# Layer 0 of a four-layer graph network: the steps behind both hops are run slab by slab, between the units of the next slab's matmuls

## The diff under test

`dense_sum` takes an object `follow`. With it, ScalarE copies a finished slab into one buffer of 512 columns, and the steps of that slab's quad follow at once: TensorE's share is put into its program behind units 0, 1, 2, 4 and 5 of the next slab, VectorE's and ScalarE's between their steps of the slabs, and the stores behind the fourth unit load of the slab after that. Behind the last slab the steps of the last quad run alone. `Propagate` is the object of hop 1 and also splits the result for hop 2, into a second array of parts; `LeaveL0` is that of hop 2. Each has one set of buffers where the function before had one (hop 1) or two lanes (the layer's end). The accumulator in SBUF, `propagate_nodes`, the second `split_nodes` and `leave_l0` are gone.

```diff
-def dense_sum(core, k, name, parts, acc, weights=None):
+def dense_sum(core, k, name, parts, acc, weights=None, follow=None):
@@ -769,8 +771,12 @@
         owners = core.sb(ctx, f"{name}_owners", [SLOTS, 2, SLAB], F16)
         sums = [core.ps(ctx, f"{name}_dense{h}", [P, SLAB]) for h in range(2)]
         totals = [core.ps(ctx, f"{name}_totals{h}", [P, SLAB]) for h in range(2)] if weights is not None else None
-        slot_ps = core.ps(ctx, f"{name}_slot_ps", [P, SLOTS])
-        turned_ps = core.ps(ctx, f"{name}_slot_turned", [P, D + 1])
+        if follow is None:
+            slot_ps = core.ps(ctx, f"{name}_slot_ps", [P, SLOTS])
+            turned_ps = core.ps(ctx, f"{name}_slot_turned", [P, D + 1])
+        else:
+            follow.allocate(ctx)
+            slot_ps, turned_ps = follow.slot_ps, follow.slot_turned
         loaded = [core.sem(f"{name}_unit_loaded{r}") for r in range(UNIT_RING)]
         slots_loaded = core.sem(f"{name}_slots_loaded")
         used = core.sem(f"{name}_unit_used")
@@ -797,10 +803,23 @@
                     sp.dma_start(units[:, u % UNIT_RING, 0:n_blocks, 0:b - a, :],
                                  k.adjacency[:, bass.ds(s * BLOCK, n_blocks), a:b, :]
                                  ).then_inc(loaded[u % UNIT_RING], 16)
-            with sp.Fori(0, FULL_SLABS) as s:
-                load(s, BLOCK)
-            load(FULL_SLABS, last_blocks)
+                    if follow is not None and u == UNIT_RING - 1 and not (isinstance(s, int) and s < 2):
+                        follow.store(sp, s - 2)
+            if follow is None:
+                with sp.Fori(0, FULL_SLABS) as s:
+                    load(s, BLOCK)
+                load(FULL_SLABS, last_blocks)
+            else:
+                follow.load_weights(sp)
+                load(0, BLOCK)
+                load(1, BLOCK)
+                with sp.Fori(2, FULL_SLABS) as s:
+                    load(s, BLOCK)
+                load(FULL_SLABS, last_blocks)
+                follow.store(sp, FULL_SLABS - 1)
+                follow.store(sp, FULL_SLABS)
+                follow.store_end(sp)
         @block.tensor
         def _(pe):
@@ -810,6 +829,8 @@
                 return nc.tensor.matmul(totals[h][at:at + 32, 0:n], weights[:, t, :], edges,
                                         start=t < 4, stop=t + 4 >= SRC_TILES and (close or t % 4 > 0))
+            if follow is not None:
+                follow.prepare_tensor(pe)
             pe.wait_ge(slots_loaded, 16)
             for t in range(SRC_TILES):
                 for part in range(3):
@@ -822,7 +843,10 @@
             def slab(s, h, n_blocks, turn_slots=False):
                 n = n_blocks * BLOCK * TARGETS
-                pe.wait_ge(drained, s + 1)
+                if follow is None:
+                    pe.wait_ge(drained, s + 1)
+                elif not (isinstance(s, int) and s < 2):
+                    follow.A.wait(pe, s - 2, follow.drains)
                 for u in range(UNITS):
                     r = u % UNIT_RING
                     pe.wait_ge(loaded[r], s * (16 * UNITS // UNIT_RING) + 16 * (u // UNIT_RING + 1))
@@ -836,6 +860,8 @@
                         for t in range(UNIT_EDGES[u], UNIT_EDGES[u + 1]):
                             mm = add_total(h, n, t, units[:, r, 0:n_blocks, t - UNIT_EDGES[u], :])
                     mm.then_inc(used, 1)
+                    if follow is not None and not (isinstance(s, int) and s == 0):
+                        follow.tensor(pe, u, s - 1)
                 if turn_slots:
                     pe.wait_ge(slot_copied, 1)
                     pe.wait_ge(owned, 1)
@@ -860,6 +886,9 @@
                 for h in range(2):
                     slab(i * 2 + h, h, BLOCK)
             slab(FULL_SLABS, 0, last_blocks)
+            if follow is not None:
+                for u in range(UNITS):
+                    follow.tensor(pe, u, FULL_SLABS)
         @block.scalar
         def _(act):
@@ -873,11 +902,20 @@
             def drain(s, h, n):
                 act.wait_ge(summed, s + 1)
+                if follow is not None:
+                    follow.T.wait_before(act, s, 1)
+                    nc.scalar.copy(follow.features[:, 0:n], sums[h][:, 0:n]).then_inc(follow.A.sem, 1)
+                    if weights is not None:
+                        nc.scalar.copy(follow.counts[:, 0:n], totals[h][:, 0:n]).then_inc(follow.A.sem, 1)
+                    follow.scalar(act, s)
+                    return
                 last = nc.scalar.copy(acc[:, 0, bass.ds(s * SLAB, n)], sums[h][:, 0:n])
                 if weights is not None:
                     last = nc.scalar.copy(acc[:, 1, bass.ds(s * SLAB, n)], totals[h][:, 0:n])
                 last.then_inc(drained, 1)
+            if follow is not None:
+                follow.prepare_scalar(act)
             with act.Fori(0, FULL_SLABS // 2) as i:
                 for h in range(2):
                     drain(i * 2 + h, h, SLAB)
@@ -887,6 +925,8 @@
         def _(dve):
             nc.vector.memset(ones[:], 1.0)
             nc.vector.memset(slot_weights[:], 0.0)
+            if follow is not None:
+                follow.prepare_vector(dve)
             def own(s, h):
@@ -913,14 +953,26 @@
             if weights is not None:
                 dve.wait_ge(slot_split, 5)
                 nc.vector.tensor_copy(slot_weights[:, 0:3], slot_parts[:, :, D]).then_inc(slot_split, 1)
-            with dve.Fori(1, FULL_SLABS // 2) as i:
-                for h in range(2):
-                    own(i * 2 + h, h)
-            own(FULL_SLABS, 0)
+            if follow is None:
+                with dve.Fori(1, FULL_SLABS // 2) as i:
+                    for h in range(2):
+                        own(i * 2 + h, h)
+                own(FULL_SLABS, 0)
+            else:
+                with dve.Fori(1, FULL_SLABS // 2) as i:
+                    for h in range(2):
+                        own(i * 2 + h, h)
+                        follow.vector(dve, i * 2 + h - 2)
+                own(FULL_SLABS, 0)
+                for s in range(FULL_SLABS - 2, FULL_SLABS + 1):
+                    follow.vector(dve, s)
         @block.gpsimd
         def _(pool):
-            nc.gpsimd.memset(acc[:, :, NODES_PAD:], 0.0)
+            if follow is None:
+                nc.gpsimd.memset(acc[:, :, NODES_PAD:], 0.0)
+            else:
+                follow.transfers(pool)
 LANES = range(2)
@@ -971,57 +1023,96 @@
     return dram[bass.ds(i * (QUAD * P), QUAD * P), :].rearrange("(t p) f -> p t f", p=P)
-def propagate_nodes(core, k, acc):
...
+class Propagate:
+    drains = 1
+    def __init__(self, core, k, parts):
+        self.core, self.nc, self.k, self.parts = core, core.nc, k, parts
+    def allocate(self, ctx):
+        core = self.core
+        self.features = core.sb(ctx, "hop_features", [P, QUAD * P])
+        self.weighted = core.sb(ctx, "hop_weighted", [P, QUAD, D])
+        self.rest = core.sb(ctx, "hop_rest", [P, QUAD, D])
+        self.c_acc = core.sb(ctx, "hop_c_acc", [P, TILES])
+        self.c_self = core.sb(ctx, "hop_c_self", [P, TILES])
+        self.nodes = core.ps(ctx, "hop_nodes", [P, QUAD, D])
+        self.slot_ps = core.ps(ctx, "hop_slot_ps", [P, SLOTS])
+        self.slot_turned = core.ps(ctx, "hop_slot_turned", [P, D + 1])
+        self.coeff = core.sem("hop_coefficients")
+        self.A = Steps(core, "hop_scalar", 3)
+        self.T = Steps(core, "hop_tensor", 1)
+        self.V = Steps(core, "hop_vector", 5)
...
+    def tensor(self, pe, u, i):
+        if u == 0:
+            self.A.wait(pe, i, 1)
+            self.V.wait_before(pe, i, 1)
+            for t in range(QUAD):
+                mm = self.nc.tensor.transpose(self.nodes[:, t, :], self.features[:, t * P:(t + 1) * P],
+                                              self.k.ident[:])
+            mm.then_inc(self.T.sem, 1)
+    def of_quad(self, i):
+        count = SRC_TILES - (QUADS - 1) * QUAD if isinstance(i, int) and i == QUADS - 1 else QUAD
+        return bass.ds(i * QUAD, count), count
+    def scalar(self, act, i):
+        nc = self.nc
+        at, n = self.of_quad(i)
+        self.V.wait(act, i, 3)
+        nc.scalar.copy(self.parts[:, at, 0, :], self.k.scaled[:, at, :]).then_inc(self.A.sem, 1)
+        self.V.wait(act, i, 4)
+        nc.scalar.copy(self.parts[:, at, 1, :], self.rest[:, 0:n, :]).then_inc(self.A.sem, 1)
+    def vector(self, dve, i):
+        nc, A, T, V = self.nc, self.A, self.T, self.V
+        at, n = self.of_quad(i)
+        scaled = self.k.scaled[:, at, :]
+        T.wait(dve, i, 1)
+        nc.vector.tensor_tensor(self.weighted[:, 0:n, :], self.nodes[:, 0:n, :], wide(self.c_acc[:, at], D),
+                                ALU.mult).then_inc(V.sem, 1)
+        nc.vector.tensor_tensor(scaled, scaled, wide(self.c_self[:, at], D), ALU.mult).then_inc(V.sem, 1)
+        V.wait(dve, i, 2)
+        nc.vector.tensor_tensor(scaled, scaled, self.weighted[:, 0:n, :], ALU.add).then_inc(V.sem, 1)
+        A.wait(dve, i, 2)
```

(185 more changed lines are left out.)

121 lines of the change are left out of this document (13 added, 108 removed).

## The computation

```python
def _appnp(x, edge_index):            # K = 2, ALPHA = 0.5
    ...
    dinv = jnp.where(deg > 0, jax.lax.rsqrt(deg), 0.0)
    norm = dinv[src] * ew * dinv[dst]
    h = x
    for _ in range(K):
        msg = norm[:, None] * x[src]
        agg = jax.ops.segment_sum(msg, dst, num_segments=n)
        x = (1.0 - ALPHA) * agg + ALPHA * h
    return x

# layer 0
x = jax.nn.relu(_appnp(x, edge_index))
x = x @ w1.T + b1
x = x @ w2.T + b2
# layer 1 (attention) begins with
h = jnp.matmul(x, weight).reshape(n, HEADS, OUT_CH)

x = _layernorm(x + _L0_gnn_ref(x, edge_index, ...))
```

## Baseline

| what | value |
|---|---|
| median of 3 runs | 5497.72 us (5495.27 to 5498.1) |
| profiled execution: time, span | 5497.85 us, 5496.2 us |
| PE (TensorE) busy | 3526.7 us, 64% |
| DVE (VectorE) busy | 2870.3 us, 52% |
| ACT (ScalarE) busy | 2232.2 us, 41% |
| POOL (GpSimd) busy | 1791.4 us, 33% |
| matmuls of L833 in both hops of layer 0 | 782.5 us in 3822 instructions |
| mean rate of all DMA engines | 127 GB/s |

### Its profile

The page is one execution under the profiler, slowest core; times in us unless marked ns, Lnnn a source line. Parts: engine busy times, 40 slices in busy tenths (PEclk is TensorE's granted clock), DMA queues, the critical chain, the costliest instruction groups (busy, mean ns, idle before and its releaser), DMA issues. The chain is left out here.

```text
span 5496.2 us, 85560 instructions
## 1 busy us (share of the span) xinstructions
PE 3526.7 (64%) x17964; PEld 2126.5 (39%) x17965; DVE 2870.3 (52%) x9217; ACT 2232.2 (41%) x4798; POOL 1791.4 (33%) x1946
## 2 busy tenths in 40 slices
PE   3555555699699863576666642999664455555553
PEld 1222211344344452465566641333332333333333
DVE  8777777100300032455565556000255788888886
ACT  5888887100100012455555532000112455556553
POOL 2011010000000004777777710000005777777740
PEclk8667776899799855555555555999867788888885
DMA  2222222566366413444444302555326666666642
GB/s 100 90 92 92 93 90 95 152 199 197 98 196 196 135 39 73 79 79 79 79 78 79 79 16 83 162 167 172 96 89 185 200 199 201 201 200 201 199 133 73
DMA packets 792785, 696.16 MB, mean 127 GB/s; under 512 B 188237, under 2 KB 733265, under 8 KB 792194
## 3 DMA queue, kind: packets, MB, share of 16 engines
q1 hardware_dynamic: 719793, 511.29, 32.2%
q0 software_dynamic: 72912, 183.94, 12.7%
HBM read 582.33 MB, written 112.61 MB: 126 GB/s over the span
## 5 line engine op out<-in xcount | busy, mean ns | idle before, releaser
L1597 POOL DMA_INDIRECT l_rows<-l_table,l_index x1664 | 1644.3, 988 | 630.0 <-issue 489.3
L833 PE MATMUL hop_dense<-hop_units,l_parts 128*128 128x512 f16 (+1 forms) x3822 | 782.5, 367 | 2.3 <-DMA hop_units<-adjacency 1.5
L1739 PE MATMUL l_sums<-l_hot,l_message 128*128 128x128 f32 x3328 | 630.2, 360 | 235.8 <-DVE l_message L1774 131.3
L663 PE MATMUL adj_count_ps<-adj_pair,adj_pick 128*128 128x392 f16 x1616 | 507.2, 453 | 380.8 <-ACT adj_count_ps L692 350.5
L1739 PEld LDWEIGHTS l_sums<-l_hot,l_message 128*128 128x128 f32 x3328 | 567.7, 263 | 335.7 <-issue 262.2
L1826 DVE TENSOR_TENSOR l_acc<-l_acc,l_sums 128x128 f32 x1664 | 450.4, 284 | 180.4 <-PE l_sums L1739 121.8
L833 PEld LDWEIGHTS hop_dense<-hop_units,l_parts 128*128 128x128 bf16 x3822 | 361.4, 98 | 419.4 <-DMA hop_units<-adjacency 1.9
L559 DVE TENSOR_SCALAR adj_pair<-adj_iota,adj_now 128x392 f16<-128x392 f16 x1616 | 509.9, 316 | 0.0
L557 DVE TENSOR_SCALAR adj_pick<-adj_iota,adj_now 128x128 f16<-128x128 f16 x1616 | 400.8, 248 | 195.9 <-PE adj_count_ps L663 181.8
L663 PEld LDWEIGHTS adj_count_ps<-adj_pair,adj_pick 128*128 128x128 f16 x1616 | 177.0, 110 | 708.0 <-issue 589.1
L1667 ACT ACTIVATE l_hot<-iota,local_dst 128x128 f32<-128x128 f32 x1248 | 397.0, 388 | 120.5 <-PE l_sums L1739 116.2
(11 more groups left out here) (383 smaller groups left out, 4107.8 us busy)
## 6 DMA issues: line engine op xcount, KB each, us to landing
hop_units<-adjacency SPq DMA_DIRECT2D x168, 768.0 KB, 4.6
l_target<-l_dst_table SPq DMA_DIRECT2D x832, 96.0 KB
adjacency<-adj_stage SPq DMA_DIRECT2D x98, 784.0 KB, 3.3
l_units<-adjacency SPq DMA_DIRECT2D x84, 768.0 KB, 4.4
l_local_all<-local_rows SPq DMA_DIRECT2D x416, 128.0 KB
l_rows<-l_table,l_index POOLq DMA_INDIRECT x1664
hop_units<-adjacency SPq DMA_DIRECT2D x24, 896.0 KB, 5.0
l_target<-l_dst_table SPq DMA_DIRECT2D x832, 2.0 KB
```

What stands on the lines that cost most here:

```text
L663: nc.tensor.matmul(count_ps[:, bass.ds(bank_at, PAIRED)], pick[:, r, :], pair[:, r, :], start=False, stop=False, skip_group_check=True).th ...
L833: mm = nc.tensor.matmul(sums[h][:, 0:n], parts[:, t, part, :], edges, start=first and part == 0, stop=False)
L1597: nc.gpsimd.indirect_dma_start(out=rows[:, r, c, :], out_offset=None, in_=table, in_offset=bass.IndirectOffsetOnAxis(ap=index[:, r * GROUP ...
L1739: mm = nc.tensor.matmul(sums[h][:, 0, c, :], message[:, h, c, :], hot[:, h, c, :], start=True, stop=True)
```

## Measured

New time over old: 0.9719, so faster.

| what | before | after |
|---|---|---|
| median | 5497.91 us (5495.27 to 5501.27, 4 runs) | 5343.3 us (5341.23 to 5346.81, 4 runs) |
| ratio | | 0.9719, 95% interval 0.9702 to 0.9736 |
| profiled span | 5496.2 us | 5341.5 us |
| PE busy | 3526.7 us | 3497.5 us |
| DVE busy | 2870.3 us | 2868.4 us |

The account below looks back on a forecast made before the run. The prediction took TensorE to bound the slab stages and summed -257 + 74 + 8 + 31 + 8 + 2 = -134 us, so 5364 us, range 5342 to 5395.

Parts of the forecast that it names:

- stretches behind the hops, taken away: After hops 1 and 2: chains of short steps at a clock of 0.53 to 0.55, 61 and 196 us, removed: -257 us.
- steps of 11 quads in hop 2: Hop 2: TensorE work of the layer's end between slab matmuls, about 6.7 us a quad with switching, +74 us.
- transposes in hop 1: Hop 1: only transposes join the slabs' matmuls, 0.7 us each time, +8 us in all.
- the last two quads of the layer's end: Behind hop 2's last full slab: two exposed quads, 40 us less 9 us of short-slab matmuls, +31 us.
- the last quad of hop 1: End of hop 1: last quad exposed, from VectorE and ScalarE work over 13 quads and handovers, about +8 us.
- weight loads ahead of hop 2: Before hop 2: the layer's weight loads cost +2 us.
- The chains fit behind a slab: In the hops: a slab takes some 33 us with the other engines nearly idle, so their chains fit behind it.
- TensorE's time comes back: Hop 2: the moved steps cost TensorE time, 6.0 us a quad if the clock stays high, 74 us over 11 quads.
- 0.7 us for switching: Hop 2: allowance per quad for switching, raising 6.0 us to about 6.7 us.
- Hop 1's term: Hop 1: its transposes, 0.7 us each time, were to add 8 us.
- The exposed ends: Ends of both hops and weight loads: 31 us for two quads, 8 us for hop 1's last, 2 us for loads.
- The way to a slower kernel: Both hops: waits between units drop TensorE's clock to 0.55, adding some 600 us, about 5960 us; chance of slower 0.03.

## Review

### Why the prediction was right, and where its terms were off

The measured time lies 1.3 us inside the lower end of the range (5342 to 5395 us). Cut at the same events in both traces, the terms are:

| term | forecast, us | measured, us |
|---|---|---|
| stretches behind the hops, taken away | -257 | -259.6 |
| steps of 11 quads in hop 2 | +74 | +60.2 |
| transposes in hop 1 | +8 | +2.2 |
| the last two quads of the layer's end | +31 | +33.0 |
| the last quad of hop 1 | +8 | +3.9 |
| weight loads ahead of hop 2 | +2 | +4.0 |
| sum | -134 | -156.3 |

The stretches are 65.5 and 199.7 us, less the 5.6 us from the issue of the slot load (hop 2's first load) to hop 2's first matmul, which the forecast did not count either.

**The main cause.** Behind hop 1 TensorE had stood idle for 52 of 65.5 us and behind hop 2 for 74 of 199.7 us, in chains of short steps, and what it did there ran for the most part at the low clock. The change takes both away, as it runs these steps inside the hops, between the units of the next slab's dense matmuls. After hop 1 the stretch of 65.5 us became 13.5 us and 2.2 us more in the hop; after hop 2 the 199.7 us became 24.1 us and 69.1 us more in the hop. By TensorE's busy time in those stretches and hops: its idle time fell by 101 us (43 around hop 1, 58 around hop 2) and the time of its matmuls by 55 us (7 and 48), as the same f32 products run at a granted clock of 0.99 to 1.00 instead of 0.52 to 0.55. That is 156 us; the span fell by 154.7. (The page shows only 29 us less busy time of TensorE in the whole kernel, since matmuls of later stages took longer in the run after, those of `l_seen` against `l_pick` in f32 343 us for 323, without moving the end.) With only hop 2's half made, the kernel took 5396.0 us against 5497.4 us before, so that half is worth 101 us and the other, by difference, 53 us.

**"The chains fit behind a slab" held, and it is what the gain hangs on.** The prediction let VectorE's and ScalarE's steps run under the slab's dense matmuls at no cost. TensorE's idle time in hop 2 went from 2.3 to 4.8 us, and its only waits for such a step, 1.2 and 1.8 us, are in the short last slab. With the same five steps of TensorE behind a single unit of each slab of hop 2, so that it waits for the others in between, the kernel took 5496.9 us against 5497.4 us before: 91 us of waiting and 62 us of slower matmuls took back as much as both hops had gained.

**"TensorE's time comes back" held; its size was too large.** The prediction gave a quad of the layer's end 6.0 us at the high clock and 0.7 us for switching, 74 us for 11 quads. It costs 5.47 us, 60 us for 11: four transposes displace 0.44 us of dense matmuls instead of 0.5, the linear step 3.22 instead of 3.5, the product for layer 1 0.93 instead of 1.0, and the 0.7 us for switching, which no trace of before had shown, was not there: a full slab takes 37.85 us instead of 32.38 us, which is the 5.47 us of the steps and nothing more. With the transposes and that product issued twice, a slab took 2.23 us more again, the work added, except where the clock fell behind the linear step (five slabs, 1.7 us each). This term is the largest part of the miss, 14 us of 21 (5364 us forecast, 5343.3 measured).

**Hop 1's term was too large as well.** Forecast were 8 us for its transposes; hop 1 grew by 2.2 us. Twelve groups of 0.44 us are 5 us (busy time 406.0 to 410.7), and 2.5 us of idle time went away. Of these the trace of before shows 1.3 us as a wait for the load of a unit and 0.4 us as one for ScalarE, which copies the slot sum; slabs 0 and 1 no longer wait for that copy. The rest stays open, and none of it was tested alone.

**The exposed ends came out as forecast in sum, 40.9 us for 41, but by errors that cancel.** Two quads of the layer's end were to cost 31 us: 11 in the short last slab and 20 behind it. They cost 8.9 us (69.1 - 60.2) and 24.1 us. The last quad of hop 1 took 3.2 us, 3.9 with the handover to the next stage, and not 8, as it has one tile of 128 nodes instead of four and its steps take 0.3 us instead of 0.7. The weight loads ahead of hop 2 cost 4.0 us and not 2: from the issue of the slot load to hop 2's first slot matmul 9.6 us pass, before 5.6.

**The way to a slower kernel did not come.** The prediction named gaps between the units, which would bring the clock of both hops to 0.55 and the kernel to about 5960 us. As built there are no such gaps and the clock in hop 2 stayed at 0.99. With the steps bunched behind one unit, waits of 2.6, 0.7, 4.0 and 0.7 us in a slab brought it to 0.85 on average. So waits between the steps do lower the clock, but 0.55 throughout was too bleak: the clock comes back within a few us of dense matmuls. "TensorE: Matmul & The Clock Gate" of the Trainium skill, in its section "Part 1: The HAM clock gate (the "warmup" mystery)", lists two states of the clock, 1.2 and 2.4 GHz. The windows of these traces agree: 0.50 (4 us inside a fall of the bunched run), 1.00 elsewhere, and 0.85 only as a mean over both.

**Clock or hiding.** Before the change, with filling matmuls that lifted the clock of the layer's end from 0.55 to 0.80, the stretch fell from 199.7 to 177 us. So a better clock alone buys 23 us or more there (a heavier filling, 50 matmuls a quad instead of 24, had 0.88 and 197 us; that it took back its gain with TensorE's own time is the likely reason), and the changed kernel's 93 us for the same work need the waits to be hidden too. How long the stretch would be at the full clock with no filling wasn't measured.

### What to carry to other kernels

A stage of short steps that hand over between engines, next to a stage that one engine bounds, is best run as steps inside it: price it by the time of the bounding engine alone, at the clock of that stage, and leave out a charge for switching (0 of the 5.47 us here). Space the steps so that the other engines finish between them, since waits can be paid twice, as idle time (91 us here) and as a slower clock behind it (62 us). Doubling the inserted steps tells quickly whether the host engine is the bound.

### What the runs showed of the hardware that was not expected

TensorE's clock fell without any idle time. With the linear step doubled, 32 f32 instructions in 7.2 us of which half contract over a single row, TensorE was busy for every one of the 36 us around it, and the granted clock went from 1.00 to 0.61 and 0.53 near the step's end and was back at 1.00 some 6 us after it. With the step single, 3.2 us long, hop 2 kept 0.99; one stretch of its trace, from 1788 to 1827 us, had 0.96, behind such a step. With the other steps doubled and this one single, the fall came behind it in five slabs, where the 36 dense matmuls that follow took 9.6 us instead of 7.94. "TensorE: Matmul & The Clock Gate" of the Trainium skill advises, in "Why this matters for your kernels", against idle gaps between bursts of matmuls; the run with the steps behind one unit agrees with that (0.85 in hop 2), while this fall had no gap in front of it. Whether f32, the one-row contractions or both bring it about wasn't tried.
